# Inverse norms' spread issued by ScalarE instead of SyncE, with another order of calls in the layers and of steps in the first attention

## The diff under test

In the layers the two DMAs that spread a unit's inverse norms are issued by ScalarE, at the head of the next slot, instead of by SyncE. The lists of calls of VectorE, ScalarE and TensorE are reordered: TensorE projects k, multiplies the former slot's values, projects q, and only then scores and sums squares; VectorE normalises the former unit at the head of the slot; several helpers are cut in two. The moves of v come a slot later. In the first attention x comes in two halves, ScalarE squares the deviations and takes half of the transposed tokens, scores are issued in pairs with the value products in halves between them, and the last group has three score tiles in place of two. The maxima of the next group are spread otherwise over the steps.

```diff
@@ -226,7 +229,7 @@
         GUARD = MAXIMA * KC
@@ -240,10 +243,18 @@
         G_STEPS = g_order()
         G_AT = {s: n for n, s in enumerate(G_STEPS)}
         gbank = lambda n: pG[:, (n % 2) * BANK:(n % 2 + 1) * BANK]
+        LAST_GROUP = (NG - 1) * KT * GROUP
+        def score_tile(n):
+            return (pS0, pS1)[n % 2] if n < LAST_GROUP else (pS0, pS1, pG)[(n - LAST_GROUP) % 3]
...
         def sync(sp, load_next):
-            sp.dma_start(xtok[:, :, :], x.rearrange("(t p) d -> p t d", p=P)).then_inc(x_in, 16)
+            tokens = x.rearrange("(t p) d -> p t d", p=P)
+            for part in range(2):
+                sp.dma_start(xtok[:, half_of(part), :], tokens[:, half_of(part), :]).then_inc(x_in[part], 16)
...
         def vector(dve):
-            bc = lambda t: t[:, :].rearrange("p (t o) -> p t o", o=1).broadcast_to([P, KT, D])
-            dve.wait_ge(x_in, 16)
...
-            nc.vector.tensor_tensor(xc[:, :, :], xtok[:, :, :], bc(mean), ALU.subtract).then_inc(ln, 1)
-            dve.wait_ge(ln, 2)
-            nc.vector.tensor_tensor(sq[:, :, :], xc[:, :, :], xc[:, :, :], ALU.mult).then_inc(ln, 1)
-            dve.wait_ge(ln, 3)
-            nc.vector.tensor_reduce(var[:, :], sq[:, :, :], axis=AX.X, op=ALU.add).then_inc(ln, 1)
...
+            def token_sums(part):
+                dve.wait_ge(x_in[part], 16)
+                nc.vector.tensor_reduce(total[:, half_of(part)], xtok[:, half_of(part), :], axis=AX.X, op=ALU.add).then_inc(summed, 1)
+            def centre_tokens(part):
+                dve.wait_ge(mean_scaled, part + 1)
+                nc.vector.tensor_tensor(xc[:, half_of(part), :], xtok[:, half_of(part), :], bc(mean, part), ALU.add).then_inc(centred, 1)
...
             dve.wait_ge(rstd_done, 1)
-            nc.vector.tensor_tensor(sq[:, :, :], xc[:, :, :], bc(rstd), ALU.mult).then_inc(xn_ready, 1)
-            dve.wait_ge(transposed, 1)
-            nc.vector.tensor_copy(xnt[:, :], pG[:, :]).then_inc(xnt_ready, 1)
+            for part in range(2):
+                nc.vector.tensor_tensor(sq[:, half_of(part), :], xc[:, half_of(part), :], bc(rstd, part), ALU.mult).then_inc(xn_ready, 1)
+            dve.wait_ge(transposed, 2)
+            nc.vector.tensor_copy(xnt[:, S // 2:S], pG[:, S // 2:S]).then_inc(xnt_ready, 1)
...
         def scalar(act, split_high):
             nc.scalar.preload_act_table_set(EXP_LN_SET)
-            act.wait_ge(ln, 1)
-            nc.scalar.activation(mean[:, :], total[:, :], ACT.Copy, scale=1.0 / D).then_inc(mean_scaled, 1)
             act.wait_ge(eps_set, 1)
-            act.wait_ge(ln, 4)
+            for part in range(2):
+                act.wait_ge(summed, part + 1)
+                nc.scalar.activation(mean[:, half_of(part)], total[:, half_of(part)], ACT.Copy, scale=-1.0 / D).then_inc(mean_scaled, 1)
+                act.wait_ge(mean_scaled, part + 1)
+                for t in range(half_of(part).start, half_of(part).stop):
+                    ins = nc.scalar.activation(dev[:, t, :], xtok[:, t, :], ACT.Square, bias=mean[:, t:t + 1], accum_out=var[:, t:t + 1])
+            ins.then_inc(squared_tokens, 1)
...
+            act.wait_ge(transposed, 1)
+            nc.scalar.activation(xnt[:, 0:S // 2], pG[:, 0:S // 2], ACT.Copy).then_inc(xnt_first, 1)
...
+            for part in range(2):
+                pe.wait_ge(xn_ready, part + 1)
+                for t in range(half_of(part).start, half_of(part).stop):
+                    last = nc.tensor.transpose(pG[:, t * P:(t + 1) * P], sq[:, t, :], ident)
+                last.then_inc(transposed, 1)
...
+                    if n == 0 and c == 1:
+                        pe.wait_ge(xnt_ready, 1)
...
-                if n >= 2:
+                in_last = n - LAST_GROUP
+                if in_last < 2 and n >= 2:
                     pe.wait_ge(exped, n - 1)
+                elif in_last > 2:
+                    pe.wait_ge(exped, n - 2)
...
+                dst = score_tile(n)
...
+            def values(g, kt, half):
                 some = pieces(kt)
-                begun = set()
-                for n, (a, b, c, which, from_diag) in enumerate(some):
-                    first, begun = c not in begun, begun | {c}
+                middle = len(some) // 2
+                if half == 0:
+                    pe.wait_ge(exped, (g * KT + kt + 1) * GROUP)
+                    if kt == 0 and g:
+                        pe.wait_ge(acc_taken, g)
...
+                if half == 1:
+                    last.then_inc(valued, 1)
...
-                    for at in range(2 * GROUP):
-                        for i in maxima[len(maxima) * at // (2 * GROUP):len(maxima) * (at + 1) // (2 * GROUP)]:
+                    def eighths(lo, hi):
+                        for i in maxima[len(maxima) * lo // 8:len(maxima) * hi // 8]:
                             g_step("max", g + 1, i)
-                        if at % 2 == 0:
-                            score(g, kt, at // 2)
-                        elif at == 3 and kt + g >= 1:
-                            values(g - (kt == 0), (kt - 1) % KT)
-                        elif at == 5 and kt == KT - 2 and g + 1 < NG:
-                            g_step("turn", g + 1, 0)
-            values(NG - 1, KT - 1)
+                    before = (g - (kt == 0), (kt - 1) % KT) if g or kt else None
+                    eighths(0, 3)
+                    score(g, kt, 0)
+                    score(g, kt, 1)
+                    eighths(3, 5)
+                    if before:
+                        values(*before, 0)
+                    eighths(5, 6)
+                    if kt == KT - 2 and g + 1 < NG:
+                        g_step("turn", g + 1, 0)
+                    eighths(6, 7)
+                    score(g, kt, 2)
+                    score(g, kt, 3)
+                    eighths(7, 8)
+                    if before:
+                        values(*before, 1)
+            values(NG - 1, KT - 1, 0)
+            values(NG - 1, KT - 1, 1)
@@ -726,16 +774,6 @@
                 for a in range(2):
                     sp.dma_start(swp[1 - a:P:2, u % 2, :, 0:n], raw[a:P:2, u % 2, :, 0:n]).then_inc(swapped[u % 2], 16)
-            def spread(u):
-
-                n = TN[chunk(u)]
-                sp.wait_ge(rinvc_ready, u + 1)
-                if u >= 2:
-                    sp.wait_ge(qk_ready, u - 1)
-                for k in range(2):
-                    both = rinvc[HALF * k:HALF * (k + 1), u % 2, 0:n].rearrange("p (o n) -> p o n", o=1).broadcast_to([HALF, 2, n])
-                    sp.dma_start(rinv[:, u % 2, k, 0:n], both).then_inc(rinv_in[u % 2], 16)
@@ -769,20 +807,20 @@
                     lanes = inv_scr[:, g, :].rearrange("i (o n) -> i o n", o=1).broadcast_to([GROUP, LANE, W])
                     sp.dma_start(a_inv, lanes).then_inc(inv_in, 16)
-            for s in range(NU):
-                swap(s)
-                spread(s)
-                invert_denominators(s)
+            for s in range(NU + 1):
+                if s < NU:
+                    swap(s)
+                    invert_denominators(s)
                 f, at = s // NP, s % NP
-                if at == 0:
-                    move_tile(f, 0, 0)
-                if at == 1:
-                    move_tile(f, 0, 1)
+                if s and at == 2:
                     move_tile(f, 0, 2)
                     move_ends(f, 0)
-                if 2 <= at < 5:
-                    move_tile(f, 1, at - 2)
-                if at == 5:
+                if at == 1:
+                    move_tile(f, 0, 0)
+                    move_tile(f, 0, 1)
+                if 3 <= at < 6:
+                    move_tile(f, 1, at - 3)
+                if at == 6:
                     move_ends(f, 1)
@@ -839,7 +877,7 @@
                 new, older, soft = units_of(s, 0, 1, 2)
                 if older is not None:
                     add_rotated(older)
-                for k in splits_of(s - 1) if s else ():
+                for k in splits_of(s):
                     split_low(pool, k)
@@ -983,34 +1034,41 @@
                 else:
                     ins.then_inc(xa_ready, 1)
-            for s in range(LAST_SLOT):
-                new, older, soft = units_of(s, 0, 1, 2)
-                if (f := at_ffn(s, 4)) is not None:
-                    centre(f)
+            for s in range(LAST_SLOT + 1):
+                older, soft = units_of(s, 1, 2)
+                former_older, former_soft = units_of(s - 1, 1, 2)
+                if (f := at_ffn(s - 1, 7)) is not None and f + C < NF:
+                    split_low_tokens(f + C)
                 if older is not None:
-                    rotate(older, 1)
-                if soft is not None:
-                    soften(soft)
-                if (f := at_ffn(s, 3)) is not None:
-                    mid_stream(f)
+                    rotate(older, 0)
+                if former_older is not None:
+                    normalise(former_older)
+                if former_soft is not None:
```

(238 more changed lines are left out.)

22 lines of the change are left out of this document (14 added, 8 removed).

## What the kernel has to compute

```python
x = L0_attn_x                       # 4 x 1024 x 128
xn = layernorm(x)
# first attention: 16 heads of 8, rope, softmax over all 1024 keys, then the causal mask
a = attn_ref(xn, w_q, w_k, w_v, w_o)
# six layers: local attention (16 heads of 64, window 32, l2-normalised q and k, rope) and a gated FFN
y = xn
for i in range(6):
    y = attn_layer(shift_tokens(y), Wqkv[i], q_scale[i], k_scale[i], Wo[i]) + y
    y = ffn_layer(shift_tokens(y), ln_g[i], ln_b[i], W1[i], b1[i], W2[i], b2[i]) + y
out = x + a + y
```

## The kernel as it stood

| | |
|---|---|
| time, median of 3 runs | 869.39 us (868.75 to 872.99) |
| the profiled execution | 872.05 us, span 870.5 us on its slowest core |
| all cores, span | 863.0 to 870.5 us, granted clock 0.949 to 0.967 |
| busy: PE, PEld | 727.5 us (84%), 459.4 us (53%) |
| busy: DVE, ACT, POOL | 572.7 us (66%), 562.3 us (65%), 375.6 us (43%) |
| DMA | 103.64 MB, mean 119 GB/s |

### Profiler output for the unedited kernel

The page is one execution under the profiler, slowest core; times in us unless marked ns, Lnnn a source line. Parts: engine busy times, 40 slices in busy tenths (PEclk is TensorE's granted clock), DMA queues, the critical chain, the costliest instruction groups (busy, mean ns, idle before and its releaser), DMA issues.

```text
span 870.5 us, 30488 instructions; the slowest of 8 cores (863.0 to 870.5 us)
## 1 busy us (share of the span) xinstructions
PE 727.5 (84%) x10528; PEld 459.4 (53%) x10528; DVE 572.7 (66%) x974; ACT 562.3 (65%) x1131; POOL 375.6 (43%) x333
## 2 busy tenths in 40 slices
PE   2968888777799899989989889888888888788884
PEld 1524333334566565655656556555665566455662
DVE  3657566604778776787767677668766668576752
ACT  0305555676667788677777677777767677576732
POOL 9503113253545454464544445445543445444420
PEclk9759999999999999999999899999999989899986
DMA  3138000014656465564545545466444644435410
GB/s 97 57 69 212 25 2 2 2 38 137 186 154 172 127 162 161 149 184 119 154 132 155 158 126 152 130 168 166 122 140 117 179 132 118 121 92 160 134 41 14
DMA packets 90637, 103.64 MB, mean 119 GB/s; under 512 B 10868, under 2 KB 80500, under 8 KB 90228
## 3 DMA queue, kind: packets, MB, share of 16 engines
q1 hardware_dynamic: 90488, 101.69, 42.4%
HBM read 24.06 MB, written 1.55 MB: 29 GB/s over the span
## 4 chain that ended last, share of the span: by engine, by line
PE 35%; DVE 17%; issue 15%; DMA 11%; ACT 10%; SPq 6%; POOL 5%; DVEq 1%; ACTq 0%; POOLq 0%
DMA swp<-raw 7%; PE pqk L1195 4%; PE a_pacc L496 4%; POOL rot L832 3%; PE pscore L1225 3%; DVE a_halfmax L361 3%; DVE swp L911 3%; DMA rinv<-rinvc 3%; PE a_pS L462 2%; PE pqk L1204 2%; PE a_pG L445 2%; DVE qkn L922 2%; PE pattn L1253 2%; PE pqk L1272 2%; ACT sq L1066 2%
## 5 line engine op out<-in xcount | busy, mean ns | idle before, releaser
L832 POOL TENSOR_TENSOR rot<-rot,swp 128x640 f32<-128x640 f32 (+5 forms) x96 | 145.0, 1510 | 138.9 <-DVE swp L911 136.8
L836 POOL TENSOR_TENSOR prob<-prob,rec 128x320 f32<-128x320 f32 (+2 forms) x96 | 114.0, 1188 | 204.2 <-DVE rec L940 204.2
L922 DVE SCALAR_TENSOR_TENSOR qkn<-rinv,rot 128x640 f32<-128x640 f32 (+5 forms) x96 | 89.9, 937 | 72.7 <-POOL rot L832 45.0
L911 DVE TENSOR_TENSOR swp<-swp,table 128x640 f32<-128x640 f32 (+5 forms) x96 | 94.8, 988 | 53.3 <-DMA swp<-raw 53.2
L416 ACT ACTIVATE a_work<-a_pS 128x544 f32<-128x544 f32 x128 | 76.0, 623 | 77.5 <-PE a_pS L462 76.6
L911 DVE TENSOR_TENSOR rot<-raw,table 128x640 f32<-128x640 f32 (+5 forms) x96 | 78.3, 815 | 31.5 <-ACT raw L1067 30.8
L1204 PE MATMUL pqk<-sq,consts 128*64 128x320 f32 (+5 forms) x384 | 72.7, 452 | 22.7 <-ACT sq L1066 21.1
L1062 ACT ACTIVATE raw<-pqk,scales 128x320 f32<-128x320 f32 (+5 forms) x96 | 49.9, 520 | 61.7 <-PE pqk L1195 61.5
L361 DVE TENSOR_REDUCE a_halfmax<-a_pG 128x1 f32<-128x512 f32 x102 | 66.2, 686 | 35.3 <-PE a_pG L445 34.0
L1253 PEld LDWEIGHTS pattn<-probt,va 64*64 64x64 f32 x1856 | 59.5, 134 | 42.4 <-issue 42.4
L318 POOL TENSOR_TENSOR a_diag<-a_work,a_misc 128x128 f32<-128x128 f32 (+1 forms) x80 | 33.2, 417 | 111.7 <-ACT a_work L416 110.3
(11 more groups left out here) (155 smaller groups left out, 1590.2 us busy)
## 6 DMA issues: line engine op xcount, KB each, us to landing
swp<-raw SPq DMA_DIRECT2D x112, 160.0 KB, 2.5
rinv<-rinvc SPq DMA_DIRECT2D x112, 160.0 KB, 2.9
vb<-va SPq DMA_DIRECT2D x52, 192.0 KB, 3.2
raw_w<-in_w_qk SPq DMA_DIRECT2D x48, 128.0 KB, 2.6
vb<-va SPq DMA_DIRECT2D x32, 128.0 KB, 2.9
raw_w<-in_w_v SPq DMA_DIRECT2D x24, 128.0 KB, 2.7
wo<-in_w_oB SPq DMA_DIRECT2D x24, 128.0 KB, 2.8
swp<-raw SPq DMA_DIRECT2D x16, 192.0 KB, 2.2
```

What stands on the lines that cost most here:

```text
L832: nc.gpsimd.tensor_tensor(rot[:, u % 2, :, 0:n], rot[:, u % 2, :, 0:n], swp[:, u % 2, :, 0:n], ALU.add).then_inc(rotated, 1)
L836: nc.gpsimd.tensor_tensor(prob_view(u), prob_view(u), by_column(rec, u), ALU.mult).then_inc(prob_ready, 1)
L911: nc.vector.tensor_tensor(dst[:, u % 2, :, 0:n], src[:, u % 2, :, 0:n], table[:, which:4:2, lo:hi], ALU.mult).then_inc(done, 1)
L922: nc.vector.scalar_tensor_tensor(qkn[:, q:k + 1:k - q, lo:hi], rinv[:, u % 2, :, 0:n], 1e12, rot[:, u % 2, :, 0:n], ALU.min, ALU.mult).the ...
```

## Measured

The kernel now needs 1.7% more time.

The kernel became slower: 885.99 us median (882.12 to 888.94) against 871.19 us, a ratio of 1.0166 with a 95% interval of 1.0109 to 1.0224. The profiled execution took 887.75 us, with a span of 885.2 us on its slowest core.

What follows compares the result with a forecast made beforehand. TensorE was taken to bound the layers, with some 65 us of idle time to win; 18 us from the layers, 2 from the layernorm and 4 from the first attention gave 869 - 18 - 2 - 4 = 845, stated as 846 us, range 822 to 874.

Steps and rivals of the forecast that it cites:

- The rival that it named: Layers: ScalarE stops 0.4 us per issue in most of 96 slots, 38 us; about 885 us; slower by over 0.5%: 0.18.
- the 32 us of waits: Layers, TensorE: all 16.7 us waiting for ScalarE's squares and two thirds of 23.1 us for normalised q and k.
- 6 us ahead of the layers: Before the layers: 2 us from the layernorm's shorter VectorE chain, 4 us from the first attention's last group.
- TensorE sets the pace in the layers, so its idle time is what a new order can win.: Layers: TensorE busy 88.78 of 100 us, so at most about 65 us of 610 us can be won.
- The new order takes away about 32 us of waits, and the time falls by as much.: Layers: scores and output projection before the sums of squares remove 32 us of TensorE's waits; net of issues about 18 us.
- Swaps are issued sooner, as SyncE's queue loses two issues a slot.: Layers, SyncE's queue: earlier swaps, against VectorE's 49.4 us wait for swapped rows; no separate gain was counted.
- The issues cost 0.4 us in some 35 slots with value projections, 14 us.: Layers, ScalarE: hardly any room in slots with value projections, so a charge of 14 us against the gain.
- 94 us in 100: Layers, ScalarE's expected load: 76 us in 100 busy before, plus about 113 us of issues over 96 slots.
- 1.18 us a slot: Layers, ScalarE: issue time of a pair of spread DMAs, about 113 us over 96 slots.
- The layernorm gives 2 us and the last group of the first attention 4 us.: Ahead of the layers: two or three fewer chained VectorE steps, 2 us; a third tile and paired scores, 4 us.

## Review

### Why the prediction was wrong

The forecast was 846 us, faster; the kernel took 885.99 us against 871.19 us, slower by 1.7%. The rival that it named, ScalarE stopping for each issue on the path from unit to unit with 0.4 us lost in most slots and only half of the 32 us of waits won back, is what happened. That its figure of 885 us was met within 1 us is in part luck: it counted 38 us lost, 16 us won by the order and 6 us ahead of the layers, where the runs show 40, 14 and 11 us.

**The main cause: the two DMA issues of the spread stand on ScalarE between the exponential that ends one unit's inverse norm and the copies for the next unit that TensorE waits for.** With these two issues put back on SyncE and all else as changed the kernel took 848.07 us, ratio 0.9709 instead of 1.0166: 4.6 points, 40 us, or 40 / 96 = 0.41 us in each of 96 slots. With them left on ScalarE but behind its copies of k and q it took 854.83 us, ratio 0.9827. So about 30 of the 40 us are the price of the place; what the other 10 us are stays open. TensorE's granted clock from 200 to 800 us was 0.97 before, after, and with the issues put back. The Trainium skill, in "DMA: Bandwidth & Descriptors", section "Issuing engines are not separate DMA queues", says that starting DMAs on several engines saves only the sequencer time of starting them, usually small beside the DMA itself. The trace agrees on the sizes (a median issue of 0.571 us on ScalarE, 3.0 us to landing), and the runs add that such a small time counts when it falls on the path that repeats in every slot.

- *TensorE sets the pace in the layers, so its idle time is what a new order can win.* Right for the new order with the spread on SyncE, where TensorE holds 65% of the chain that ended last. It failed for the kernel as changed: there TensorE holds 40%, ScalarE and its issues 32%, and TensorE was busy for 517 us of the 600 from 200 to 800 us, less than the 527 us of before.
- *The new order takes away about 32 us of waits, and the time falls by as much.* The waits went as forecast: with the spread on SyncE, TensorE's wait for the normalised q and k from 200 to 820 us was 26.7 us in the old order and 3.8 us in the new, and its wait for the squares 16.5 us in the old, and 2.2 us in the whole of the new. The time did not follow in full: the new order was 1.6 points, 14 us, faster than the old (ratios 0.9709 and 0.9872). What took the place of these waits was not followed up.
- *Swaps are issued sooner, as SyncE's queue loses two issues a slot.* VectorE's wait for swapped rows fell from 49.4 us before to 9.3 us in the change. The new order with the spread on SyncE still has 32.1 us of it over the same stretch, from 250 to 860 us, and with both issues on ScalarE behind its copies it is 1.9 us in all. So the larger part of the fall comes with the issues that leave SyncE, as forecast, but it did not pay for them.
- *The issues cost 0.4 us in some 35 slots with value projections, 14 us.* This is the step that failed. It counted ScalarE's time as a sum against a slot, 94 us in 100, and charged only the slots where the sum is full. But ScalarE is part of a ring: from the inverse norm of one unit over the copies for the next unit, TensorE's output projection and sums of squares, and the logarithm, to the next inverse norm. These are the lines that head the chain that ended last, the issues with 10% first among them, and a stop in that ring can delay a slot whether its sum is full or not. It cost 40 us instead of 14. The price was not 1.18 us a slot either: with one issue on each engine ScalarE was idle 75.2 us before its copy of k, against 21.1 us with none, and the kernel took 839.97 us. The likely reading is that one issue fits into the time for which TensorE still has work and two do not; that hardly any issue was stretched with one on each engine can be a part of it. And the stop of ScalarE came out longer than the 1.18 us of the pair that the forecast read: with the pause ahead of it and behind it, ScalarE stood still 1.54 us around a pair of 1.19 us, and 2.44 us around one of 2.09 us.
- *The layernorm gives 2 us and the last group of the first attention 4 us.* With the new layernorm and first attention alone the kernel took 858.88 us, ratio 0.9872: 11 us, not 6. The last group gave what was forecast: from the copy of the third group's sums to that of the fourth took 198.11 - 172.27 = 25.8 us before and 184.46 - 162.88 = 21.6 us after. The rest came from the two groups in between, which the forecast left out: 35.7 and 35.2 us before, 32.6 and 30.3 us after. By the first of these copies, layernorm and first group together, 101.39 - 100.06 = 1.3 us had been won on these two cores, and nothing over all eight: the median core makes this copy at 99.7 us before and 100.2 us after. So the 2 us of the layernorm are not seen. The lines, before and after:

```profile
101.39 0.63 ACT L404 ACTIVATE oa<-a_pacc 128x544 f32<-128x544 f32 x1
137.04 0.63 ACT L404 ACTIVATE oa<-a_pacc 128x544 f32<-128x544 f32 x1
172.27 0.63 ACT L404 ACTIVATE oa<-a_pacc 128x544 f32<-128x544 f32 x1
198.11 0.63 ACT L404 ACTIVATE oa<-a_pacc 128x544 f32<-128x544 f32 x1 [1.39 <-PE a_pacc L496]
```

```profile
100.06 0.62 ACT L430 ACTIVATE oa<-a_pacc 128x544 f32<-128x544 f32 x1 [0.71 <-PE a_pacc L529]
132.63 0.62 ACT L430 ACTIVATE oa<-a_pacc 128x544 f32<-128x544 f32 x1 [0.71 <-PE a_pacc L529]
162.88 0.62 ACT L430 ACTIVATE oa<-a_pacc 128x544 f32<-128x544 f32 x1
184.46 0.63 ACT L430 ACTIVATE oa<-a_pacc 128x544 f32<-128x544 f32 x1 [1.39 <-PE a_pacc L529]
```

In sum: 11 us won ahead of the layers, 14 us by their order, 40 us lost by the issues, 15 us slower; measured 14.8 us. The three are differences between ratios of the same chain of kernels, so that they add up proves nothing more. Which part of the new first attention won the time in its middle groups was not tried apart, and neither were the parts of the new order in the layers.

### What to carry to other kernels

Before a DMA issue is moved to a compute engine, find the instruction of that engine on which the slowest loop waits and see whether the issue comes before or after it in the engine's list; the sum of the engine's busy time does not tell. The same two issues cost 40 us ahead of that instruction and about 10 us behind it. A stop can be free up to the slack that another engine leaves, so half of a harmful move may cost nothing: with one issue on each engine the kernel took 839.97 us, with both on ScalarE 885.99 us.

### What the runs showed of the hardware that was not expected

- An issue takes about as long on ScalarE as on SyncE, a median of 571 ns after against 586 ns before. Where it waited for the exponential just ahead of it, ScalarE did no activation from that wait to the end of the issue and a little beyond: 1.54 us idle around a pair of 1.19 us.
- When the two issues of the spread stand in a row on one engine, some are stretched: up to 3363 ns with both on ScalarE, and up to 3797 ns with both on SyncE, where ScalarE issued no DMA at all. Issues of the other engine at the same time do not explain it: ScalarE's pair from 474.23 us took 2.09 us while SyncE issued from 474.46 us (below), but its pair from 467.69 us took 1.19 us while SyncE issued for 1.27 us from 467.62 us.

```profile
474.46 1.88 SPq L759 DMA_DIRECT2D w<-in_w  x1
```

  With one issue of the spread on each engine, at the same time, none of the 192 took over 617 ns on the slowest core, and over all eight cores a single one did, 782 ns. Why is not shown.
- An issue on ScalarE can overlap with activations: put behind the copies of k and q, where what it waits for was long done, the two issues at 475.26 and 475.82 us ran while the squares (from 475.11 us, 0.70 us) and the copy of q (from 475.71 us, 0.52 us) were being computed.
